# The attention's first-row projections, taken into the last row of the stage before it

**Profiler page.** One profiled execution on the slowest core, in us unless ns is written; L12 is line 12 of the kernel. 1 busy time (PEld: TensorE's weight loads), 2 busy tenths in 40 slices (PEclk: granted clock), 3 DMA queues, 4 the chain that ended last, 5 costly groups with the idle time before them and its releaser, 6 DMA issues.

```text
span 1679.5 us, 30626 instructions
## 1 busy us (share of the span) xinstructions
PE 1617.3 (96%) x12274; PEld 1281.6 (76%) x12274; DVE 859.0 (51%) x1327; ACT 555.6 (33%) x963; POOL 163.9 (10%) x190
## 2 busy tenths in 40 slices
PE   6999999859999999999999899999999999999998
PEld 5777777647777777777777688888888888888886
DVE  5565455326877778788787344141414224141413
ACT  4333333216546456356474331111111111111111
POOL 4650000020201021011110000000000000000000
PEclk9999999979999999999999999999999999999998
DMA  8434333010102102022022443020030303030100
GB/s 164 117 122 86 75 95 85 34 63 2 58 0 81 56 25 81 0 81 81 0 101 71 132 155 146 1 96 35 20 111 0 131 0 131 0 131 0 69 32 26
DMA packets 50699, 113.16 MB, mean 67 GB/s; under 512 B 13321, under 2 KB 24665, under 8 KB 42466
## 3 DMA queue, kind: packets, MB, share of 16 engines
q1 hardware_dynamic: 47906, 99.95, 18.5%
q0 software_dynamic: 1600, 4.25, 1.4%
q10 hardware_dynamic: 1152, 8.39, 1.2%
HBM read 78.98 MB, written 33.59 MB: 67 GB/s over the span
## 4 chain that ended last, share of the span: by engine, by line
PE 75%; issue 2%; DVE 1%; ACT 1%; PEld 0%; PEldq 0%; POOL 0%; DVEq 0%; ACTq 0%; POOLq 0%
PE m_ps L1361 9%; PE m_ps L1359 9%; PE m_ps L1360 9%; PE a_ps L122 7%; PE a_ps L124 7%; PE a_ps L123 7%; PE m_ps L1373 5%; PE m_ps L1375 5%; PE m_ps L1374 5%; PE a_att L1134 3%; PE a_ps L1246 2%; PE a_ps L1155 2%; PE a_ps L1241 1%; PE m_ps L1716 1%; PE a_ps L1204 1%
## 5 line engine op out<-in xcount | busy, mean ns | idle before, releaser
L1359 PE MATMUL m_ps<-m_xshi,m_w 128*128 128x512 f32 x680 | 267.9, 394 | 0.0
L1361 PE MATMUL m_ps<-m_xshi,m_w 128*128 128x512 f32 x680 | 266.3, 392 | 0.0
L1360 PE MATMUL m_ps<-m_xslo,m_w 128*128 128x512 f32 x680 | 266.2, 392 | 0.0
L1591 DVE TENSOR_TENSOR m_h<-m_ps,m_silu 128x512 f32<-128x512 f32 x85 | 58.7, 691 | 403.7 <-PE m_ps L1361 403.7
L1655 ACT ACTIVATE m_silu<-m_ps 128x512 f32<-128x512 f32 x85 | 50.8, 598 | 334.1 <-PE m_ps L1361 334.1
L1361 PEld LDWEIGHTS m_ps<-m_xshi,m_w 128*128 128x128 f32 x680 | 127.5, 188 | 28.7
L1360 PEld LDWEIGHTS m_ps<-m_xslo,m_w 128*128 128x128 f32 x680 | 127.6, 188 | 28.4 <-issue 0.2
L1359 PEld LDWEIGHTS m_ps<-m_xshi,m_w 128*128 128x128 f32 x680 | 127.6, 188 | 28.2 <-issue 0.2
L970 POOL TENSOR_TENSOR row<-row,a_r 128x512 f32<-128x512 f32 x36 | 56.6, 1602 | 399.2 <-DMA a_r<-scratch_r 399.2
L910 DVE TENSOR_TENSOR a_a<-a_att,causal 128x1024 f32<-128x1024 f32 x64 | 75.2, 1217 | 11.9 <-PE a_att L1134 11.8
L1373 PE MATMUL m_ps<-m_h0hi,m_w 128*128 128x512 f32 x192 | 75.3, 392 | 0.0
(11 more groups left out here) (276 smaller groups left out, 3499.2 us busy)
## 6 DMA issues: line engine op xcount, KB each, us to landing
row<-scratch_xn SPq DMA_DIRECT2D x16, 1024.0 KB, 4.9
row<-scratch_xmid SPq DMA_DIRECT2D x16, 1024.0 KB, 7.3
m_xt<-in_L_attn_W SPq DMA_DIRECT2D x33, 256.0 KB, 3.0
f_xt<-in_L_attn_x SPq DMA_DIRECT2D x32, 256.0 KB, 8.0
scratch_xn<-row SPq DMA_DIRECT2D x8, 1024.0 KB, 9.2
scratch_gate<-row ACTq DMA_DIRECT2D x8, 1024.0 KB, 3.9
scratch_xmid<-row SPq DMA_DIRECT2D x8, 1024.0 KB, 3.9
row<-scratch_gate SPq DMA_DIRECT2D x8, 1024.0 KB, 10.5
```

Source lines behind the costliest of these rows:

```text
L1359: pe.matmul(ps, wh, xh, start=k == 0, stop=False)
L1360: pe.matmul(ps, wh, xl, start=False, stop=False)
L1361: ins = pe.matmul(ps, wl, xh, start=False, stop=k == LAST)
L1591: dve.tensor_tensor(h[n], dense.region(f"b{j}"), silu[n], ALU.mult).then_inc(dense.taken_sem(f"b{j}"), 1)
```

**Starting point.**

| what | before |
|---|---|
| median of three runs | 1687.07 us |
| profiled execution, its own time | 1681.19 us |
| its span | 1679.5 us |
| TensorE busy | 1617.3 us, 96% |
| VectorE busy | 859.0 us, 51% |
| ScalarE busy | 555.6 us, 33% |
| GpSimd busy | 163.9 us, 10% |
| mean granted TensorE clock | 0.989 |

**Task.**

```python
def attention(x):                                   # rmsnorm, 16 heads, kd 16, hd 32
    xn = rmsnorm(x, ln1_w)
    q = xn @ Wq                                     # 512 -> 256
    k = xn @ Wk * scaling                           # 512 -> 256
    gk = log_sigmoid(xn @ Wkg1 @ Wkg2 + bkg2) / 16  # 512 -> 16 -> 256
    v = xn @ Wv                                     # 512 -> 512
    g = xn @ Wg + bg                                # 512 -> 512
    # S = S * exp(gk) + k v^T;  o = q S for each of 512 tokens, then normalised per head
    x = x + (silu(g) * o) @ Wo
    xn2 = rmsnorm(x, ln2_w)
    return x + silu(xn2 @ W1) * (xn2 @ W3) @ W2

def mixture(x):                                     # 8 low-rank experts, rank 64
    h = relu(x @ W1 + b1)
    alpha = softmax(h @ W2 + b2)
    return sum_k alpha_k * (U_k (V_k x))

xn = layernorm(x)                                   # x is 8 rows of 512 tokens x 512
out = x + attention(xn) * silu(mixture(xn))
```

**Patch.** Both stages now lie in one instruction block, without the barrier between them. The slots of the first stage's last row carry work of the attention's row 0: in the slot "norm" VectorE and ScalarE split its scaled input, in the new slot "lent" TensorE does the inner gate and the keys, in the slot "h" the key gates and the queries. Their results use the first stage's PSUM regions that the missing next row would have had. The input and its scale are loaded after row 0 of the first stage instead of after row 7, and the SBUF order is such that the attention's buffers lie over dead ones. The clearing of the attention PSUM banks is split off and stands after the key gates' sums. In all rows the load of the Silu table goes from before the copies of `alpha` to after the Relu of h, and SyncE issues the first load of x before it increments the semaphores to their starting values.

```diff
+class Lent:
+    def __init__(self, i, places):
+        self.i, self.places = i, places
...
+    def free(self, result, _):
+        ring, theirs = self.places[result]
+        return ring.free(theirs, self.i)
...
         def sync(sp, credits, first_load):
             def load(i):
-                sp.wait_ge(*turn.ready_before(f"xn{LAST}", i))
+                if not isinstance(i, int) or i > 0:
+                    sp.wait_ge(*turn.ready_before(f"xn{LAST}", i))
...
             def weights(_):
+                count.credits(sp)
...
             def body(i, ahead):
                 ahead("x")
                 ahead("r1")
                 ahead("xn")
+                if isinstance(i, int) and i == 0:
+                    sp.wait_ge(s_turned, 2 * KT)
+                    sp.wait_ge(*count.at("xn_out", 0))
+                    sp.wait_ge(*count.at("r1_out", 0))
+                    first_load()
-            sp.dma_start(u_in, row(xn_d, 0).rearrange("o p m t -> p (o m) t")).then_inc(s_next, 16)
-            sp.wait_ge(s_next, 16)
...
# first stage, ScalarE body
-                act.preload_act_table_set(SILU_SET)
+                ahead("lent")
...
                 ahead("h")
+                act.preload_act_table_set(SILU_SET)
...
# first stage, TensorE body: after v, before the turning of alpha
+                ahead("lent")
...
# attention
+        first = Lent(NB, {"u": (f.turn, "xn0"), "k0": (f.turn, "xn2"), "k1": (f.turn, "xn3"),
+                          "z0": (f.dense, "h0"), "z1": (f.dense, "h1"), "q0": (f.dense, "h2"), "q1": (f.dense, "h3")})
...
+            def clear_weights():
+                for m in range(KT):
+                    dve.wait_ge(*f.dense.taken(f"u{m}", NB - 1))
                 for ps in ps_att:
                     for strip in range(2):
                         dve.memset(ps[:, strip], 0.0)
...
+            def first_row(part):
+                if part == "norm":
+                    dve.wait_ge(w["ready"], 1)
+                    clear()
+                    split(0)
+                elif part == "split":
+                    inner_gate(0, first)
+
+            f.vector(dve, first_row)
+            dve.wait_ge(*f.count.at("r1_out", NB - 1))
+            sum_gates(0, first)
+            clear_weights()
+            weigh_upper(0, first)
+            weigh_last(0)
+            weigh_decayed(0)
...
+            def first_row(part):
+                if part == "norm":
+                    act.wait_ge(w["ready"], 1)
+                    split(0)
+                elif part == "lent":
+                    for name in ("k0", "k1"):
+                        parts[name](0, first)
+                elif part == "h":
+                    soft_gates(0, first)
+                    for name in ("q0", "q1"):
+                        parts[name](0, first)
+
+            f.scalar(act, first_row)
             act.preload_act_table_set(EXP_LN_SET)
-            loop_parts(act, NB, parts, body, skip=front.scalar(act))
+            value(0, 0)
+            exponentials(0)
+            output_gate(0)
+            loop_parts(act, NB, parts, body, skip=front.scalar(act), first=False)
...
+            def first_row(part):
+                if part == "xn":
+                    pass_over(pe, f.turn, ["xn1"], NB)
+                elif part == "lent":
+                    pe.wait_ge(w["ready"], 1)
+                    for k in range(KT):
+                        pe.wait_ge(*count.at("xalo", 0, k + 1))
+                    inner_gate(0, first)
+                    keys(0, first)
+                    linear(0, "k", wk, xa_hl, 1, first)
+                elif part == "h":
+                    key_gates(0, first)
+                    for m in range(GR):
+                        linear(0, "q", wq, xa_hl, m, first)
+
+            f.tensor(pe, first_row)
+            for part in parts:
+                pass_over(pe, dense, late.get(part, []), -1)
+                if part in ("v0", "v1", "g"):
+                    parts[part](0)
+                else:
+                    pass_over(pe, dense, early[part], 0)
```

More of the change, by code:

```diff
@@ L99, in taken_before, with region, ready_sem, taken_sem @@
         return self.value("taken", result, i, 0, 1)
+class Lent:
+    def __init__(self, i, places):
+        self.i, self.places = i, places
+    def region(self, result):
+        ring, theirs = self.places[result]
+        return ring.region(theirs)
+    def ready_sem(self, result):
+        ring, theirs = self.places[result]
+        return ring.ready_sem(theirs)
+    def taken_sem(self, result):
+        ring, theirs = self.places[result]
+        return ring.taken_sem(theirs)
+    def free(self, result, _):
+        ring, theirs = self.places[result]
+        return ring.free(theirs, self.i)
+    def ready(self, result, _):
+        ring, theirs = self.places[result]
+        return ring.ready(theirs, self.i)
+    def taken(self, result, _):
+        ring, theirs = self.places[result]
+        return ring.taken(theirs, self.i)
 def pass_over(pe, ring, results, i):
@@ L270, in prepare_attention_weights @@
         step(pool.tensor_tensor(lo, s, hi.bitcast(F32), ALU.subtract))
+    pool.sem_inc(w["ready"], 1)
 def phase_f(nc, outer, background, consts, shared, x, U, V, W1, b1, W2, b2, xn_d, r1_d, gate_d):
@@ L281, in sb @@
             return ctx.enter_context(nc.sbuf_tensor("f_" + name, shape, dt))[:]
-        w1 = [sb(f"w1{a}", [P, KT, D], F32R) for a in ("hi", "lo")]
-        vt = [sb(f"vt{a}", [P, KT, E * R], F32R) for a in ("hi", "lo")]
-        ut = [sb(f"ut{a}", [P, KT, D], F32R) for a in ("hi", "lo")]
+        room = nc.sbuf_bytes_remaining
         CT = P // KT
@@ L290, in phase_f @@
         b1_sb, b2_sb = sb("b1", [P, KT]), sb("b2", [P, E])
+        stats, mv = sb("stats", [P, TT, 6]), sb("mv", [P, TT, 2])
+        rstd, r1 = sb("rstd", [P, TT]), sb("r1", [P, TT])
+        logit, top = sb("logit", [P, TT, E]), sb("top", [P, TT])
+        sb("room", [P, (4 * 2 * D - room + nc.sbuf_bytes_remaining) // 32 * 8])
+        stage = Stage()
+        stage.room = nc.sbuf_bytes_remaining
+        w1 = [sb(f"w1{a}", [P, KT, D], F32R) for a in ("hi", "lo")]
         xt = sb("xt", [P, TT, D])
+        vt = [sb(f"vt{a}", [P, KT, E * R], F32R) for a in ("hi", "lo")]
         xn, u_in, gate = shared
@@ L297, in phase_f @@
         vx = alpha_b = gate
+        ut = [sb(f"ut{a}", [P, KT, D], F32R) for a in ("hi", "lo")]
         vx_hl = [sb(f"vx{a}", [P, KT, T], F32R) for a in ("hi", "lo")]
-        stats, mv = sb("stats", [P, TT, 6]), sb("mv", [P, TT, 2])
-        rstd, r1 = sb("rstd", [P, TT]), sb("r1", [P, TT])
-        logit, top = sb("logit", [P, TT, E]), sb("top", [P, TT])
+        r1_row = sb("r1_row", [P, T])
         psum = [ctx.enter_context(nc.psum_tensor(f"f_ps{b}", [P, 512], F32))[:] for b in range(8)]
@@ L306, in phase_f @@
         turned = [psum[n] for n in (0, 1, 2, 7)]
[L307 to L310, removed]
+        s_v, s_u, s_small, s_turned, s_whi, s_wlo, s_zero, s_half = (
+            outer.enter_context(nc.semaphore(f"fw_{n}"))
+            for n in ("v", "u", "small", "turned", "hi", "lo", "zero", "half"))
+        s_w1 = [outer.enter_context(nc.semaphore(f"fw_w1_{k}")) for k in range(KT)]
         HALF = TT // 2
@@ L314, in phase_f @@
         vu_pieces = [(turned[m], w[0][:, m, :], w[1][:, m, :]) for w in (vt, ut) for m in range(KT)]
-        count = Counts(nc, ctx, "f")
+        count = Counts(nc, outer, "f")
         for name, per in (("stats", TT), ("mv", TT), ("rstd", 2), ("m2", 2), ("r1", 2), ("norm", TT),
@@ L321, in phase_f @@
             count.add(name, per)
-        count.add("gate_out", 16, outer)
+        count.add("gate_out", 16)
         xn_parts, alphas, hs, vs, us = ([f"{n}{m}" for m in range(KT)] for n in ("xn", "alpha", "h", "v", "u"))
@@ L326, in phase_f, with gpsimd, sync @@
         LAST = KT - 1
[L327 to L331, removed]
+        s_fill, s_b1 = (outer.enter_context(nc.semaphore(f"f_{n}")) for n in ("fill", "b1"))
+        def gpsimd(pool):
             fill_constants(pool, consts, D, s_fill)
[L333 to L337, removed]
+            background(outer, pool)
+        def sync(sp, credits, first_load):
             def load(i):
-                sp.wait_ge(*turn.ready_before(f"xn{LAST}", i))
+                if not isinstance(i, int) or i > 0:
+                    sp.wait_ge(*turn.ready_before(f"xn{LAST}", i))
                 for t in range(TT):
@@ L354, in weights @@
                 sp.dma_start(b2_sb, b2.partition_broadcast(P)).then_inc(s_small, 16)
+                credits()
             def store_xn(i):
@@ L368, in body, with vector @@
                 ahead("xn")
-            loop_parts(sp, NB, {"x": load, "weights": weights, "r1": store_r1, "xn": store_xn}, body)
+                if isinstance(i, int) and i == 0:
[3 more added lines that the diff above has]
+                    first_load()
```

(142 more changed lines are left out.)

**After the run.** The edit saved 1.7% of the run time.

| what | before | after |
|---|---|---|
| median | 1687.57 us | 1657.9 us |
| profiled execution, its own time | 1681.19 us | 1657.15 us |
| its span | 1679.5 us | 1655.4 us |
| TensorE busy | 1617.3 us, 96% | 1609.1 us, 97% |
| mean granted TensorE clock | 0.989 | 0.994 |

The median of before is here that of four runs. The medians differ by 29.7 us. The ratio of after to before is 0.9832, 95% interval [0.9814, 0.9851], which is 28 us less, between 25 and 31.

The account below looks back on a forecast made before the run. TensorE was taken to bound the kernel, idle or slow at the seam of the stages; reordered products at full clock and remaining issue sum to 53.4 us against 81.6, 28 us less, giving 1658 us, between 1653 and 1666.

Parts of the forecast that it names:

- The sum of the seam: From turning alpha in the last row to the attention's first weights: 53.4 us against 81.6, 28 us less.
- inner gate and keys: Seam, before u: 32 products at full clock, 7.8 us, with a short wait for the inner gate's region.
- turning, key gates and queries: Seam, before u: turning 2.7 us, key gates and queries 7.1 us, partly in the old 5.5 us wait.
- u and the step to the values: Seam, after the queries: u's 48 products at full clock, 11.2 us.
- values and output gates: Seam, after u: 22.3 us, hiding some 12 us of VectorE and ScalarE work.
- the 2.3 us of issue: End of the seam, before the attention's first weights: issue time expected to stay.
- The chains on the other engines: After u: VectorE's and ScalarE's memsets, products and exponentials, some 12 us, hide behind values and output gates.
- The forecast's way to a slower kernel: Table load, exposed vector chain and new issue waits use up the gain and more: 1691 us; slower given 0.02.
- the Silu table load in all 8 rows: Part of the slower case: the moved table load lies on the path in every row, costing 10 us.
- VectorE's chain behind u: Part of the slower case: the vector chain after u is exposed, costing 12 us.
- some 3 us of issue at three places: Part of the slower case: new issue waits of some 3 us at three places.
- The step that failed: the start: Kernel start: first load of x, issued before the semaphore increments, may bring up to 1 us more gain.

**Why the prediction was right, and the step that was not.**

The main cause: the seam of the two stages was full of waits and of products at a low clock, and the change puts independent products into the waits. From the end of the last v to the attention's first weights TensorE took 81.6 us before and 54.3 us after, with the same 219 instructions. That is 27.3 us: 20.7 us of idle time, of which 12.2 us stood between the stages behind a barrier, semaphore increments, a load and the first split, and 6.6 us of slow clock (mean 0.87 before, 1.00 after). The measured ratio 0.9832 is 28 us, and on another set of runs 0.9872, 22 us.

- The sum of the seam. The forecast added up the products at full clock, with the waits that would stay, to 53.4 us; measured were 54.3. Piece by piece: inner gate and keys 7.8 forecast, 7.8 measured; turning, key gates and queries 9.8 forecast, 9.6 measured; u and the step to the values 11.2 forecast, 12.0 measured, since a wait of 0.96 us stands before the values; values and output gates 22.3 forecast, 22.4 measured; the 2.3 us of issue stayed, at 2.4.
- What filled what. With one block, the early load and the early split, but all key, gate and query products after u, the seam took 67.1 us and the kernel 1668.54 us against 1685.31 us before. With the keys and the inner gate lent as well it took 61.8 us and 1663.26 us, and with the key gates and queries too 54.3 us. With neither slot, and the split late, it took 71.9 us and 1676.56 us. So of the 27.3 us of the traces 9.7 come with the one block, together with the semaphore increments and the load of the scale that leave the seam, which no run takes apart; 4.8 come with the early split, and 5.3 and 7.5 with the two slots.
- The clock. The products of the keys, which took 8.9 us at 0.69, now take 6.0 us at 1.00, and the queries 5.7 us at 1.00, where they took 9.0 us at 0.81 with a wait of 0.7 us between them. TensorE had been idle for 12.2 us ahead of the keys. The Trainium skill, "TensorE: Matmul & The Clock Gate", Part 1, says that the gated rate is the default and that activity releases it; the trace agrees, with starts 0.43 us apart behind the gap before and 0.23 us apart in the same products after.
- The chains on the other engines stayed hidden. The forecast's way to a slower kernel was the Silu table load in all 8 rows (10 us), VectorE's chain behind u (12 us) and some 3 us of issue at three places; these add up to 31 us, which would be 1690 us, where it gave 1691. Of these only the 0.96 us ahead of the values came. VectorE finished what the first weights need at 371 us, 13 us before they start. The Silu table load, moved between h and u in every row, ends at 308.54 us in the row before the last, and ScalarE then still waits 0.73 us for TensorE. In the last row ScalarE even loads tables three times more, 1.28 us each, while TensorE is in the queries and u. The Trainium skill, "ScalarE: Activation LUTs", "What ACT_TABLE_LOAD costs", gives about 1283 ns for the load itself, as measured here.
- The step that failed: the start. The forecast was up to 1 us of gain, as the first x is loaded before the semaphore increments. It is loaded 2.2 us earlier and its first turning starts at 8.1 us and not at 10.2, but TensorE then waits 2.7 us for ScalarE, which is at the first weights. And the increments of the two later stages, some 5 us of SyncE's time, had been at the seam and were now ahead of row 0's stores: x of row 1 was asked for at 23.5 us, not at 18.9, and TensorE waited 5.0 us (in a second trace 2.5 us, beside another wait of 4.6 us behind ScalarE). The seam began 4.8 us later than before. I had taken the increments out of the seam without asking where they went. With them put behind row 1's stores the kernel took 1655.26 us against 1660.93 us on the same chip, 5.7 us less. The same two kernels on separate sets of runs differed by only 0.5 us in the ratio, so the size is less sure than the sign: by the pair and the traces the term should have been about 5 us of loss.
- Why the total of 1658 was met all the same: seam -27.3, start +4.8 and the rest -1.6 give -24.1 us between the two traces, but the traced execution of before was 6.4 us faster than its median. The closeness to 1657.9 is in part luck: the missed start term and the slow median of before offset each other, and the same kernel later took 1660.93 us.

**What to carry to other kernels.**

Where two stages meet, list what TensorE waits for there and what of the next stage is ready before: the last row's free slots and free PSUM regions can carry it, and here it paid twice, for the wait and for the slow clock behind it. When work leaves a seam, set-up work too (semaphore starting values, memsets, table loads), ask which queue takes it now and what stands behind it in that queue. A gain of 3 us that a single trace doesn't show is settled only by both kernels side by side.

**What was not expected of the hardware.**

Low clock comes at other places from one execution of a kernel to the next: 380 to 400 us had 1.00 in the changed kernel's first trace and 0.91 in its second, with the same 2.4 us wait ahead of the weights in both, and 100 to 120 us 1.00 and 0.91. Why the clock fell in one of two executions with the same wait, no run shows. The part from the first weights to the end, the same in all kernels here, took between 1267.1 and 1274.7 us in the traces. The increments of semaphores by SyncE cost 5 us for two stages, where its four transfers of the first x took 1.81 us to issue. The kernel's code has 77 of these increments; 5.05 us for 77 is some 65 ns each, an estimate from this trace.
